# First feed-forward layer of three batches as three products of high and low halves, and four unread products in the tail

## The edit

Batches 0 to 2: ScalarE writes the transposed rows as tT_hi instead of tT, and VectorE writes tT_lo from the same bank. In unit 6 VectorE copies w1 to w1_hi, in unit 7 it makes w1_lo. Each fp32 product of the first layer becomes three fp32r products. TensorE now waits for the low half where it waited for tT. In the tail, four fp32r products of 128 by 128 by 128 go into a bank of scores ahead of the transposes; nothing reads them. The tail's wait counts change as tT_kept is no longer counted in the batches.

```diff
-            def keep_tT(fb):
+            def keep_tT_hi(fb):
                 act.wait_ge(tT_done, fb + 1)
-                nc.scalar.activation(tT[:, :], rows_bank[:, 0:NQ], ACT.Copy).then_inc(tT_kept, 1)
+                nc.scalar.activation(tT_hi[:, :], rows_bank[:, 0:NQ], ACT.Copy).then_inc(tT_hi_made, 1)
...
+            def keep_tT_lo(fb):
+                dve.wait_ge(tT_hi_made, fb + 1)
+                low_half(tT_lo[:, :], rows_bank[:, 0:NQ], tT_hi[:, :], tT_lo_made)
...
                 if u in XT_SLOTS:
                     keep_xT_lo(XT_SLOTS[u])
+                if fb >= 0 and p == TT_SLOT:
+                    keep_tT_lo(fb)
                 if more:
                     row_rden(u + 1, 3)
+
+                if u == 6:
+                    dve.wait_ge(ld_ffn, 3 * 16)
+                    nc.vector.tensor_copy(w1_hi[:, :], w1_sb[:, :]).then_inc(w1_hi_made, 1)
+                if u == 7:
+                    dve.wait_ge(w1_hi_made, 1)
+                    low_half(w1_lo[:, :], w1_sb[:, :], w1_hi[:, :], w1_lo_made)
...
             def hidden(fb, k):
-                pe.wait_ge(ld_ffn, 3 * 16)
-                pe.wait_ge(tT_kept, fb + 1)
+                pe.wait_ge(w1_lo_made, 1)
+                pe.wait_ge(tT_lo_made, fb + 1)
                 for j in range(2):
-                    ins = nc.tensor.matmul(hidden_bank(fb, k)[:, cols(j, NQ)], w1_sb[:, cols(2 * k + j, P)], tT[:, :],
-                                           start=True, stop=True)
+                    c = cols(2 * k + j, P)
+                    ins = three(hidden_bank(fb, k)[:, cols(j, NQ)], (w1_hi[:, c], w1_lo[:, c]), (tT_hi[:, :], tT_lo[:, :]))
                 ins.then_inc(hid_done, 1)
...
                 if fb >= 0 and p - 1 == TT_SLOT:
-                    pe.wait_ge(tT_kept, fb + 1)
+                    pe.wait_ge(tT_lo_made, fb + 1)
...
+            for _ in range(4):
+                nc.tensor.matmul(score_bank[3][:, 0:P], wq_hi[:, 0:P], wq_hi[:, 0:P], start=True, stop=True)
             for t in range(TT):
                 pe.wait_ge(t_made, LAST * TT + t + 1)
                 nc.tensor.transpose(tail_t_bank[t][:, 0:P], t_sb[:, t, :], ident[:, :]).then_inc(tT_done, 1)
                 if t == 1:
                     tail_second(0, (0, 1))
-                pe.wait_ge(tT_kept, LAST + t + 1)
+                pe.wait_ge(tT_kept, t + 1)
                 tail_hidden(t)
```

More of the change, by code:

```diff
@@ L94, in xattn_ffn_kernel @@
         tT = sb("tT", [D, NQ])
+        tT_hi, tT_lo = sb("tT_hi", [D, NQ], F32R), sb("tT_lo", [D, NQ], F32R)
+        w1_hi, w1_lo = sb("w1_hi", [D, F], F32R), sb("w1_lo", [D, F], F32R)
         hid = sb("hid", [P, FC, NQ])
@@ L140, in xattn_ffn_kernel @@
         tT_done, tT_kept = sem("tT_done"), sem("tT_kept")
+        tT_hi_made, tT_lo_made = sem("tT_hi_made"), sem("tT_lo_made")
+        w1_hi_made, w1_lo_made = sem("w1_hi_made"), sem("w1_lo_made")
         hid_done, hid_kept = sem("hid_done"), sem("hid_kept")
@@ L544, in _ @@
                 if rows_slot:
-                    keep_tT(fb)
+                    keep_tT_hi(fb)
                 if more:
```

## What the kernel has to compute

```python
x = x + xattn(layernorm(x), ctx)            # softmax(q k^T / 8) v, times Wo, plus bo
t = layernorm(x)
h = relu(t @ w1[0] + b1[0])                 # 128 -> 512: the first layer
y = t + h @ w2[0] + b2[0]                   # 512 -> 128
x = x + layernorm(y) * gamma + beta
```

## The kernel as it stood

| what | value |
|---|---|
| time, median of 3 | 249.14 us |
| profiled execution | 249.06 us, its span 247.3 us |
| TensorE (PE) busy | 238.2 us, 96% |
| ScalarE (ACT) busy | 193.1 us, 78% |
| VectorE (DVE) busy | 186.9 us, 76% |
| GpSimd (POOL) busy | 182.8 us, 74% |
| share of the chain that ended last | PE 88%, DVE 5%, DMA 2%, POOL 2% |
| granted TensorE clock | 1.0 of full speed |

### One profiled run, no edit

How to read it: one execution, slowest core, us unless ns; L and a number is a source line. 1 busy time by engine, 2 the same in 40 slices (tenths; PEclk the granted TensorE clock), 3 DMA queues, 4 the chain that set the end, 5 groups by cost and what they waited for, 6 DMA issues and landing times.

```text
span 247.3 us, 6521 instructions
## 1 busy us (share of the span) xinstructions
PE 238.2 (96%) x2506; PEld 177.6 (72%) x2506; DVE 186.9 (76%) x471; ACT 193.1 (78%) x481; POOL 182.8 (74%) x226
## 2 busy tenths in 40 slices
PE   7889999999999999999999999999999999999983
PEld 2365777777777787777777877777777877778872
DVE  1598788888888868677888669787788678866545
ACT  3789988888999668988799668998699668986521
POOL 1858899999969677988589675955588774945863
PEclk9999999999999999999999999999999999999999
DMA  6970100040000010000002000000000000000000
GB/s 163 269 205 3 24 3 0 3 97 3 0 3 3 12 25 0 3 0 3 0 3 48 8 3 3 3 0 3 0 3 4 21 3 1 1 3 3 3 21 21
DMA packets 6142, 5.98 MB, mean 24 GB/s; under 512 B 640, under 2 KB 4736, under 8 KB 6112
## 3 DMA queue, kind: packets, MB, share of 16 engines
q1 hardware_dynamic: 5440, 4.26, 6.7%
q0 software_dynamic: 560, 1.11, 2.1%
q10 hardware_dynamic: 112, 0.20, 0.4%
HBM read 3.93 MB, written 0.52 MB: 18 GB/s over the span
## 4 chain that ended last, share of the span: by engine, by line
PE 88%; DVE 5%; DMA 2%; POOL 2%; ACT 1%; issue 1%; POOLq 0%; DVEq 0%
PE pv_bank L851 23%; PE score_bank L821 17%; PE ptr_lo L838 12%; PE score_bank L859 4%; PE score_bank L755 4%; PE proj_bank L804 2%; PE pv_bank L797 2%; PE proj_bank L793 2%; PE proj_bank L792 2%; PE pv_bank L798 2%; DMA x_sb<-in_x 2%; PE ptr_hi L838 2%; PE score_bank L874 2%; DVE negmax L602 1%; PE score_bank L882 1%; PE score_bank L756 1%
## 5 line engine op out<-in xcount | busy, mean ns | idle before, releaser
L303 POOL TENSOR_TENSOR probs<-probs,rden 128x512 f32<-128x512 f32 x125 | 127.7, 1042 | 45.4 <-DVE rden L607 41.7
L458 ACT ACTIVATE probs<-score_bank,negmax 128x512 f32<-128x512 f32 x128 | 88.0, 688 | 9.7 <-DVE negmax L602 5.0
L602 DVE TENSOR_REDUCE negmax<-score_bank 128x1 f32<-128x512 f32 x128 | 84.5, 681 | 6.1 <-PE score_bank L821 5.9
L851 PE MATMUL pv_bank<-probsT,values 128*64 128x256 f32 x496 | 60.3, 385 | 0.0
L464 ACT ACTIVATE probsT<-ptr_lo 128x512 f32<-128x512 f32 x63 | 37.4, 594 | 23.8 <-PE ptr_lo L838 23.3
L617 DVE COPY probsT<-ptr_hi 128x512 f32<-128x512 f32 x63 | 43.0, 682 | 15.8 <-PE ptr_hi L838 15.8
L838 PEld LDWEIGHTS ptr_lo<-ident,probs 64*128 64x128 f32 x504 | 38.2, 139 | 16.8 <-issue 12.5
L851 PEld LDWEIGHTS pv_bank<-probsT,values 128*64 128x64 f32 x496 | 32.9, 136 | 15.5
L838 PE MATMUL ptr_lo<-ident,probs 64*128 64x64 f32 x504 | 42.8, 225 | 1.2 <-ACT values L454 0.6
L838 PE MATMUL ptr_hi<-ident,probs 64*128 64x64 f32 x504 | 43.0, 225 | 0.0
L838 PEld LDWEIGHTS ptr_hi<-ident,probs 64*128 64x128 f32 x504 | 38.2, 139 | 0.5
(11 more groups left out here) (181 smaller groups left out, 381.1 us busy)
## 6 DMA issues: line engine op xcount, KB each, us to landing
ctx_sb<-in_ctxT SPq DMA_DIRECT2D x1, 576.0 KB, 8.7
wq_sb<-in_Wq SPq DMA_DIRECT2D x2, 256.0 KB, 5.6
wo_sb<-in_Wo SPq DMA_DIRECT2D x1, 512.0 KB, 9.1
w_sb<-in_w SPq DMA_DIRECT2D x2, 256.0 KB, 7.7
wk_sb<-in_Wk SPq DMA_DIRECT2D x2, 192.0 KB, 5.5
wv_sb<-in_Wv SPq DMA_DIRECT2D x2, 192.0 KB, 5.9
x_sb<-in_x SPq DMA_DIRECT2D x1, 384.0 KB, 7.2
ctx_hi<-ctx_hi POOLq DMA_DIRECT2D x3, 128.0 KB, 2.6
```

What stands on the lines that cost most here:

```text
L303: nc.gpsimd.tensor_tensor(probs[:, u % 2, i, :], probs[:, u % 2, i, :], rden[:, u % 2, i:i + 1].to_broadcast([P, NK]), ALU.mult).then_inc( ...
L458: nc.scalar.activation(probs[:, u % 2, i, :], score_bank[i][:, :], ACT.Exp, bias=negmax[:, u % 2, i:i + 1], accum_out=den[:, u % 2, i:i + ...
L602: nc.vector.tensor_reduce(negmax[:, u % 2, i:i + 1], score_bank[i][:, :], AX_X, ALU.max, negate=True).then_inc(maxed, 1)
L851: ins = nc.tensor.matmul(pv_bank[cols(h, DH), 0:NQ], values[:, kt, c:c + DH], probsT[:, u % 2, h, kt, :], start=(kt == 0), stop=(kt == KT ...
```

## Forecast, written ahead of the run

The prediction took TensorE to bound the kernel at the first layer of batches 0 to 2. Its terms, -1.0 + 0.15 + 0.1, gave about -0.75 us, so 248.4 us, range 247.7 to 249.3 us.

## Timing with the edit

Change in run time: -0.26%.

The changed kernel takes 248.47 us (median of 22 runs, 248.10 to 249.09) where the kernel before takes 249.05 us on the same chip (22 runs, 248.61 to 249.66). The ratio is 0.9974 with a 95% interval of 0.9967 to 0.9981: 0.65 us faster, between 0.47 and 0.82 us.

What follows compares the result with a forecast made beforehand.

Steps and rivals of the forecast that it cites:

- The gain of the products: First layer of batches 0 to 2: six fp32r products for two fp32 give back 0.17 us per half-layer, 1.0 us in all.
- The wait for the low half of tT: VectorE's pass before the next scores load weights: just hidden or about 0.1 us, three times, 0 to 0.3 us.
- The two passes over w1: Units 7 and 8 start half a microsecond late on VectorE, which catches up in idle time: 0.1 us once.
- way to slower: Units 7, 8 and three with tT lack slack: 2.6 us against 1.0 won, 250.7 us; slower by over 0.3%: 0.10.
- The tail: Four fp32r products, at most 0.48 us, end inside TensorE's 0.57 us wait for the normalised rows: 0.

## Review

### Why the prediction was right in its total, and wrong in one step

The forecast was 248.4 us, in a range of 247.7 to 249.3 us, a gain of 0.75 us; measured were 248.47 us and a gain of 0.65 us (0.47 to 0.82 us). Two terms were mis-sized in opposite directions, one of them with the wrong reason.

- **The gain of the products: right.** The forecast said that TensorE's order of products is the path and that six fp32r products of 0.11 to 0.12 us replace two fp32 products that hold it for 0.86 us, 0.17 us each time and 1.0 us for six half-layers. The trace of the changed kernel has 0.70 us for six products, and wins of 0.33, 0.32 and 0.30 us for the three batches, 0.95 us. With both passes over w1 moved to later units the kernel won 0.97 us up to the last units and ran at 0.9958 of the time before. This is the main cause of the measured outcome: 0.95 us less of TensorE's time on the path.
- **The wait for the low half of tT: over-priced.** The forecast gave it 0 to 0.3 us. VectorE's pass took 0.41 us and ended 0.20 us ahead of the reciprocal that follows, and no unit between 8 and 11 lost over 0.02 us. It ended 0.12 us ahead of the weight load that waits for it, the hidden case that the forecast had allowed: 0 us.
- **The two passes over w1: this step failed.** The forecast priced them at 0.1 us once, since VectorE would catch up in its idle time. It asked only what VectorE owes TensorE, and took each pass as 0.7 us; they took 0.55 and 1.15 us. Added alone to the kernel before, the passes cost 0.43 us between two units, of which the cast alone costs 0.17 us. What they did was to stretch two of GpSimd's normalisations, 1.04 to 1.23 us and 1.06 to 1.48 us, in a stretch in which GpSimd had no slack because a pass of 2.4 us for the bias stood ahead of the normalisations: TensorE's transposes started 0.14 us after the end of a normalisation there even in the kernel before. Without that pass the loss was 0.08 us. With the same VectorE passes ahead of the residuals of units 9 and 10, where the subtraction stretched a normalisation to 1.49 us but both engines had slack, the loss was nil. VectorE's own lateness is a second limit there: one-operand passes that held it for 0.67 and 1.26 us left GpSimd at full pace and lost 0.19 us. In the changed kernel it was not the one that bound, since VectorE's copy ended 0.44 us ahead of the transposes and GpSimd's normalisation 0.15 us. The forecast's way to slower, all of VectorE's added passes as waits of TensorE, 2.6 us, came out as these 0.43 us.
- **The tail: right.** Four products which nothing reads were to end inside a wait of 0.57 us and cost nothing. Their row spans 0.66 us, where the forecast had 0.48 us at most, but it begins 0.08 us before the projections ahead of it end. Without them the way from the transpose to the last write took 7.15 us, with them 7.14 us.

The sum as it should have been: -0.95 + 0 + 0.43 + 0 = -0.52 us; the traces give -0.53 us. The 0.15 us too much for tT hid about half of the 0.33 us too little for w1; that is luck. The forecast of 0.75 us is still 0.23 us more than the traces show, and the timed runs, with an interval 0.35 us wide, can't tell the two apart.

On the collision, the Trainium skill, SBUF — State Buffer, section "Who interferes with whom", says that a VectorE instruction with two SBUF inputs, or one in a 2-port mode as a cast from SBUF to SBUF can be, contends with GpSimd, and that the one that issued first holds the shared port for its whole instruction. The traces agree. The cast ended 0.28 us after the normalisation that ran when it started, both where it took 0.55 us (normalisation to 61.64 us, cast to 61.93 us) and, with the passes moved to later units, where it took 0.94 us (81.42 and 81.71 us). The subtraction ended 0.55 us after that normalisation, both at 1.15 us (68.15 and 68.70 us) and at 0.81 us (88.37 and 88.92 us). And each slowed normalisation ended 0.9 us after VectorE's pass (62.82, 69.60 and 89.82 us). So one engine waited for the end of the other's instruction, and then the other way round. A one-input reduction slowed no normalisation (4.04 us for four). No run has the cast or the subtraction with GpSimd idle beside it, so what either takes alone is not shown.

### What to carry to other kernels

Price a new pass by every engine that it can slow, not only by the one that runs it: look up what GpSimd does in the same microsecond and how much earlier than needed it ends. A one-time preparation is cheapest in a unit where the other engine's result is early (here 1.8 us early), and not simply where its own engine looks idle. And count the time of a changed kernel by a mark that recurs in every unit; a loss of 0.43 us and wins of 0.3 us stand out there, while the two spans differ by 0.3 us from the load at the start alone.

### What the runs showed of the hardware that was not expected

- The same cast of 128x512 fp32 took 0.55 us in one place and 0.94 us in another, and the same subtraction 0.81 us and 1.15 us, by how much of a GpSimd normalisation was still to run when it started: in all these places the cast ended 0.28 us after it and the subtraction 0.55 us. GpSimd's normalisation of 128x512 beside them took 1.23, 1.48 and 1.49 us instead of 1.04 us.
- Three fp32r products in place of one fp32 product of 128 by 128 by 256 hold TensorE for 0.35 us instead of 0.43 us (0.70 and 0.86 us for two).
- The first value products start at 24.57 to 25.29 us over these runs, so the start moves the whole trace by up to 0.7 us. In six of the eight traces the chain that ended last starts with the load of x, 4.50 to 5.22 us; in the other two it starts with TensorE's first products.
